# Cross-attention product and quantised FFN on one core: a new order for the first loads

## The chip, the core and the metric

The kernel runs on one core of one Trainium2 chip. The metric is the device time of one execution in microseconds (us). The kernel before takes 979.32 us (median of 3 runs, 978.76 to 981.11). The change touches only the first DMAs of the program and the waits on them.

## The reference

`x` is [2, 1024, 2048] float32, `ctx` is [2, 2048, 2048] float32. Two layers follow each other, each with a residual:

```
x = x + matmul(fake_quant(layernorm(x), s1, z1), fake_quant(ctx, s2, z2))
x = x + ffn(layernorm(x))

fake_quant(v, s, z) = (clip(round(v / s + z), 0, 255) - z) * s

ffn(x): cw   = expand(centroids, codebooks)          # 32 rows of 2048
        soft = softmax(normalised(x @ cw.T) * ln_weight)
        m    = soft > 0.5;  qmask = any over clusters;  cmask = any over tokens
        W    = expand(codes, codebooks)               # 2048 x 2048, from 32 books of 128 x 64
        y    = (x @ W.T + bias) * (qmask x cmask)
```

The inputs that matter here: the four scalars of the quantisation (`s1`, `z1`, `s2`, `z2`, one number each), `ln_weight` (32 numbers), `codes` (int32, [32, 2048], 256 KB), `centroids` (int32, [32, 32], 4 KB), `codebooks` (float32, [32, 128, 64], 1 MB), and the context, 16 MB for each of the two batches.

## The kernel before

The 2048 tokens are 16 tiles of 128 rows. Tiles 0 to 7 are batch 0, tiles 8 to 15 batch 1. The program is written by hand, engine by engine, and every engine runs its own list in order; semaphores join them. SyncE (SP) issues nearly all transfers, in the order of its list, and a wait in that list holds back every transfer behind it.

The context of a batch comes in 16 pieces of 1 MB, `load_ctx(b, k, h)`: k counts 8 row groups, h the left and right half of the columns. For batch 0 the pieces go through four staging buffers, so that pieces of k = 0 and 1 need no wait and each later piece waits until DVE has quantised the piece two groups ahead of it (`c8_ready`). DVE turns a piece into uint8 (`quantise_ctx`, L1321), ACT or DVE widens it to float16 (`widen`, L901 or L1358), and TensorE multiplies.

The first stretch of the program does all of the following:

- Tile 0 of `x` is loaded in two halves of 512 KB (L570), DVE takes its statistics (`bn1`, L1304 and L1308), POOL makes scale and offset from them (`ln1`), ACT quantises it (L871), PE turns it (L1071).
- The four scalars and the 32 layer norm weights are loaded, each broadcast to 128 partitions, into `sv` and `lnw_b` (L585); all five count on one semaphore, `consts_loaded`. DVE waits for all five and then forms reciprocals and products (L1364 to L1369). `lnw_b` is used only much later, in `masks()` (L1521).
- The codes are loaded as int32 (L586), made uint8 by DVE (L1371), stored to a scratch tensor `codes_u8` in DRAM (L591), and the first quarter is read back broadcast over all partitions (`codes0`, L600, 2 MB). The centroids go the same way: load L587, conversion L1373, store L594, read back L598 (128 KB).
- The codebooks are loaded (L588). DVE finds their largest magnitude (L1376), PE spreads it, and DVE splits the codebooks into a high and a low float16 part, `cbh` (L1391) and `cbl` (L1393).
- DVE then quantises the two pieces of k = 0 (L1321), makes the one-hot matrix of the centroids (L1400, needs the read back of L598), and for each later group one-hot matrices of the first codes (L1410, needs `codes0`). PE expands the centroids (L1176) and builds the first weights (L1158), and takes tile 0's products group by group (L1101) as the context comes in.

From about 77 us on tiles 1 to 6 run in a loop, with the context of batch 1 loaded beside them (two pieces per tile), then tiles 7 to 15, and from 340 us on the FFN product (L1270), which is PE's alone.

Of the kernel before, what the change touches and what calls it, by code (L numbers as in the profile page):

```python
# [32 lines left out]
P = 128  # L33
# [7 lines left out]
def wait(engine, semaphore, value):  # L41

    if not (isinstance(value, int) and value <= 0):
        engine.wait_ge(semaphore, value)
# [11 lines left out]
def xattn_ffn(nc, x, ctx, s1, z1, s2, z2, codebooks, bias, lnw, codes, centroids, out):  # L56
# [24 lines left out]
    with ExitStack() as es:  # L81
        def sb(name, shape, dt):
            return es.enter_context(nc.sbuf_tensor(name, shape, dt))

        def sem(name):
            return es.enter_context(nc.semaphore(name))
# [21 lines left out]
        lnw_b = sb("lnw_b", [P, NCL], F32)  # L108
# [66 lines left out]
        def col(i, n=1):  # L175
            return sv[:, i:i + n]

        s1_c, s2_c, z1_c, z2_c = col(0), col(1), col(2), col(3)
# [23 lines left out]


        consts_loaded = sem("consts_loaded")
        cb_loaded = sem("cb_loaded")
        codes_loaded = sem("codes_loaded")
        cent_loaded = sem("cent_loaded")
# [94 lines left out]
        def stage_of(b, k, h):  # L302

            if b == 0:
                return k % 2 * 2 + h, k // 2 + 1
            return h, k + (KP // 2 + 1)
# [259 lines left out]
        def _(sp):  # L566
            def load_x(t, h):

                cols = slice(h * D // 2, (h + 1) * D // 2)
                sp.dma_start(xt[x_at(t)][:, cols], x_v[t.t][:, cols]).then_inc(x_loaded[x_at(t)][h], 16)  # L570

            def load_ctx(b, k, h):

                if b == 0:
                    wait(sp, c8_ready, (k - 2) * 2 + h + 1 if k >= 2 else 0)
                else:
                    first = isinstance(k, int) and k == 0
                    sp.wait_ge(c8_ready, (KP - 2) * 2 + h + 1 if first else (KP + k - 1) * 2 + h + 1)
                i = stage_of(b, k, h)[0]
                sp.dma_start(stage[i], ctx_v[b][k, h]).then_inc(ctx_loaded[i], 16)  # L580

            load_x(Tile(0), 0)
            load_x(Tile(0), 1)
            for c, src in ((s1_c, s1), (s2_c, s2), (z1_c, z1), (z2_c, z2), (lnw_b[:, :], lnw)):
                sp.dma_start(c, src.partition_broadcast(P)).then_inc(consts_loaded, 16)  # L585
            sp.dma_start(codes32, codes).then_inc(codes_loaded, 16)  # L586
            sp.dma_start(cent32, centroids).then_inc(cent_loaded, 16)  # L587
            sp.dma_start(cb32, codebooks.rearrange("c j s -> j c s")).then_inc(cb_loaded, 16)  # L588

            sp.wait_ge(codes8_ready, 1)  # L590
            sp.dma_start(codes_dram.rearrange("b c n -> c b n"),  # L591
                         codes8.rearrange("c (b n) -> c b n", b=OB)).then_inc(codes_stored, 16)
            sp.wait_ge(cent8_ready, 1)
            sp.dma_start(cent_dram, cent8).then_inc(cent_stored, 16)  # L594
            load_ctx(0, 0, 0)
            load_ctx(0, 0, 1)
            sp.wait_ge(cent_stored, 16)
            sp.dma_start(cent8_b, cent_dram.rearrange("c k -> (c k)").partition_broadcast(P)).then_inc(cent_b_loaded, 16)  # L598
            sp.wait_ge(codes_stored, 16)
# [263 lines left out]
        def _(act):  # L863
# [29 lines left out]
            def widen(b, k, h):  # L893
# [6 lines left out]
                cols = slice(h * N // 2, (h + 1) * N // 2)  # L900
                nc.scalar.activation(q2[:, k, :, cols], c8[:, k, :, cols], ACT.Identity, bias=nz2).then_inc(q2_act, 1)  # L901

            act.wait_ge(id32_ready, 1)
            nc.scalar.activation(id16[:, :], id32[:, :], ACT.Copy).then_inc(id16_ready, 1)
            act.wait_ge(scalars, 4)
# [392 lines left out]
        def _(dve):  # L1298
            def bn1(t):

                for n in range(4):
                    if n % 2 == 0:
                        dve.wait_ge(x_loaded[x_at(t)][n // 2], x_times(t) * 16)
                    bn = nc.vector.bn_stats(stats1[:, n, :], xt[x_at(t)][:, n * NB:(n + 1) * NB])  # L1304
                bn.then_inc(st1_done, 1)
                dve.wait_ge(st1_done, t.t + 1)
                nc.vector.memset(fence, 0.0)
                nc.vector.bn_aggr(mv1, stats1[:, :, :]).then_inc(mv1_ready, 1)  # L1308
# [51 lines left out]

            nc.vector.memset(ones_row, 1.0)
            bn1(Tile(0))
            dve.wait_ge(consts_loaded, 16 * 5)
            nc.vector.reciprocal(rs, sv[:, 0:2]).then_inc(scalars, 1)  # L1364
            nc.vector.tensor_tensor(ss, s1_c, s2_c, ALU.mult)
            nc.vector.tensor_scalar(sv[:, 7:9], sv[:, 2:4], -1.0, None, ALU.mult).then_inc(scalars, 1)
# [133 lines left out]
            def link(ins):  # L1500

                links[0] += 1
                ins.then_inc(soft, 1)
                dve.wait_ge(soft, links[0])

            def over(c):
                return c.unsqueeze(2).to_broadcast([P, T, NCL])

            def masks():

                dve.wait_ge(score_kept, T)
                link(nc.vector.tensor_scalar(sm[0], scores[:, :, :], winv, None, ALU.mult))
                link(nc.vector.tensor_reduce(sm_col[0], sm[0], AX.X, ALU.add))
                link(nc.vector.tensor_scalar(sm_col[0], sm_col[0], 1.0 / NCL, None, ALU.mult))
                link(nc.vector.tensor_tensor(sm[1], sm[0], over(sm_col[0]), ALU.subtract))
                link(nc.vector.tensor_tensor(sm[2], sm[1], sm[1], ALU.mult))
                link(nc.vector.tensor_reduce(sm_col[0], sm[2], AX.X, ALU.add))
                nc.vector.tensor_scalar(sm_col[1], sm_col[0], 1.0 / NCL, EPS, ALU.mult, ALU.add).then_inc(soft_var, 1)
                dve.wait_ge(soft_rstd, 1)
                link(nc.vector.tensor_tensor(sm[2], sm[1], over(sm_col[2]), ALU.mult))  # L1520
                link(nc.vector.tensor_tensor(sm[0], sm[2], lnw_b[:, :].unsqueeze(1).to_broadcast([P, T, NCL]), ALU.mult))  # L1521
                link(nc.vector.tensor_reduce(sm_col[0], sm[0], AX.X, ALU.max))
                nc.vector.tensor_tensor(sm[1], sm[0], over(sm_col[0]), ALU.subtract).then_inc(soft_shifted, 1)
                dve.wait_ge(soft_exp, 1)
                link(nc.vector.tensor_reduce(sm_col[0], sm[0], AX.X, ALU.add))
                link(nc.vector.tensor_scalar(sm_col[0], sm_col[0], 0.5, None, ALU.mult))
                link(nc.vector.tensor_tensor(sm[1], sm[0], over(sm_col[0]), ALU.is_gt))
                link(nc.vector.tensor_reduce(tmask[:, :], sm[1], AX.X, ALU.max))
                nc.vector.tensor_reduce(lnw_b[:, :], sm[1].rearrange("p t k -> p k t"), AX.X, ALU.max).then_inc(masks_part, 1)
                nc.vector.tensor_scalar(tokw[:, :], tmask[:, :], winv, None, ALU.mult).then_inc(tok_ready, 1)  # L1530
# [171 lines left out]
```

## Time and profile before

| what | before |
|---|---|
| median of 3 runs | 979.32 us |
| the profiled execution's own time | 982.69 us |
| its span | 980.9 us |
| PE busy | 917.5 us (94%) |
| DVE busy | 657.4 us (67%) |
| ACT busy | 336.1 us (34%) |
| POOL busy | 54.4 us (6%) |
| chain that ended last, PE's share | 71% |
| chain, DMA's share | 11% |
| chain, DVE's share | 10% |
| moved by DMA | 203.95 MB, 208 GB/s over the span |

The span is the time from the first to the last instruction of the profiled execution; 1.8 us of its own time lie around it. Busy times are sums over the whole program. The chain is followed back from the last instruction to what released each step, so that its early part tells what bounds the start. DMA's share of busy time in a window is that of the core's 16 DMA engines; in the early windows it can read a little over 1.

### The profile page before, as it was taken

To read this page: it belongs to the slowest core of one execution; us is meant where nothing else is said; L and a number is where in the kernel's file an instruction comes from. 1 tells how busy PE (TensorE), PEld (TensorE's weight loads), DVE (VectorE), ACT (ScalarE), POOL (GpSimd) and SP (SyncE) were. 2 spreads that over 40 slices of the span, in tenths; PEclk is the share of its full clock that TensorE was granted. 3 is DMA by queue.
4 is the path that set the end of the run, shared out by engine and by line. 5 is a ranking of instruction groups with operands and counts; after the bars stand their busy time and mean duration, and the time that the engine had idled before them with its cause. 6 is when DMAs were issued, how large, how long until landed. Compare 5 with 4: busy or idle time off the path is not lost.

```text
span 980.9 us, 13305 instructions
## 1 busy us (share of the span) xinstructions
PE 917.5 (94%) x5011; PEld 423.5 (43%) x5011; DVE 657.4 (67%) x1038; ACT 336.1 (34%) x416; POOL 54.4 (6%) x158
## 2 busy tenths in 40 slices
PE   0668999999999999999999999999999999999998
PEld 0213555444444454444444444444444444444443
DVE  5788877788767437387888656656648476584733
ACT  2883454486545322223232233331123121221200
POOL 0021110121111010000000000000000000000000
PEclk9989999999999999999999999999999999999999
DMA  7997987836998967588775675253644536445232
GB/s 227 412 343 280 312 311 266 304 137 212 295 276 256 275 237 230 176 241 226 207 208 188 193 250 171 87 182 107 205 151 139 172 89 204 145 157 178 86 109 74
DMA packets 97403, 203.95 MB, mean 208 GB/s; under 512 B 37280, under 2 KB 38560, under 8 KB 92960
## 3 DMA queue, kind: packets, MB, share of 16 engines
q1 hardware_dynamic: 97344, 203.15, 64.4%
q8 instruction: 38, 0.62, 0.2%
q14 instruction: 21, 0.17, 0.1%
HBM read 136.99 MB, written 58.79 MB: 200 GB/s over the span
## 4 chain that ended last, share of the span: by engine, by line
PE 71%; DMA 11%; DVE 10%; issue 4%; ACT 2%; SPq 1%; POOL 1%; DVEq 0%; ACTq 0%; POOLq 0%
PE ps L1270 56%; PE ps L1101 9%; DMA r_ctx<-in_ctx 7%; PE ps L1241 4%; DVE r_big L1321 3%; DVE r_mid L1331 1%; DMA r_mid<-in_ctx 1%; ACT r_q1T L877 1%; DVE r_mid L1343 1%; DMA r_x<-in_L_ffn_codebooks 1%; DVE r_q1T L1549 1%; DVE r_big L1561 1%; DVE stats L1334 1%; DMA r_x<-in_x 1%; DMA r_ctx<-x2T_spill 0%
## 5 line engine op out<-in xcount | busy, mean ns | idle before, releaser
L1101 PE MATMUL ps<-r_big,r_q1T 128*128 128x512 f16 x1024 | 240.6, 390 | 5.9 <-DVE r_mid L1331 2.5
L1270 PE MATMUL ps<-r_big,r_ctx 128*128 128x512 f16 x768 | 169.4, 379 | 0.0
L1101 PEld LDWEIGHTS ps<-r_big,r_q1T 128*128 128x128 f16 x1024 | 99.4, 100 | 127.7 <-issue 16.1
L1270 PEld LDWEIGHTS ps<-r_big,r_ctx 128*128 128x128 f16 x768 | 73.5, 98 | 94.2 <-issue 8.2
L1270 PE MATMUL ps<-r_big,r_x 128*128 128x512 f16 x480 | 104.9, 379 | 0.8 <-issue 0.8
L1270 PE MATMUL ps<-r_big 128*128 128x512 f16 x480 | 104.9, 379 | 0.0
L1270 PE MATMUL ps<-w,r_ctx 128*128 128x512 f16 x384 | 84.5, 379 | 0.2 <-DMA r_ctx<-x2T_spill 0.2
L1021 ACT ACTIVATE r_q1T<-ps 128x512 f32<-128x512 f32 x32 | 18.9, 592 | 170.2 <-PE ps L1270 170.2
L1270 PEld LDWEIGHTS ps<-r_big,r_x 128*128 128x128 f16 x480 | 46.8, 98 | 57.7 <-ACT ps L1004 1.2
L1270 PEld LDWEIGHTS ps<-r_big 128*128 128x128 f16 x480 | 47.0, 98 | 56.6
L1028 ACT ACTIVATE r_big<-ps 128x512 f16<-128x512 f32 x72 | 37.6, 600 | 77.1 <-PE ps L1241 77.1
L1331 DVE SCALAR_TENSOR_TENSOR r_mid<-ps,sv,r_x 128x512 f32<-128x512 f32 x56 | 41.6, 742 | 24.8 <-PE ps L1101 13.0
L883 ACT ACTIVATE r_x<-r_mid,ab 128x2048 f32<-128x2048 f32 x16 | 33.5, 2094 | 70.1 <-POOL ab L838 70.1
L1270 PEld LDWEIGHTS ps<-w,r_ctx 128*128 128x128 f16 x384 | 37.0, 98 | 45.5 <-issue 2.3
L1645 DVE TENSOR_TENSOR r_x<-ps,r_ctx 128x512 f32<-128x512 f32 x16 | 11.0, 688 | 64.1 <-PE ps L1270 64.1
L1304 DVE BATCH_NORM_STATS2 stats<-r_x 128x6 f32<-128x512 f32 x56 | 35.0, 674 | 24.5 <-DMA r_x<-in_x 24.4
L1561 DVE TENSOR_TENSOR r_big<-ps,r_big 128x512 f16<-128x512 f32 x72 | 49.1, 683 | 0.0
L1021 ACT ACTIVATE r_x<-ps 128x512 f32<-128x512 f32 x32 | 19.0, 599 | 85.4 <-PE ps L1270 75.0
L1334 DVE BATCH_NORM_STATS2 stats<-r_mid 128x6 f32<-128x512 f32 x64 | 44.4, 694 | 2.2
L901 ACT ACTIVATE r_big<-r_big,sv 128x2048 f16<-128x2048 uint8 x22 | 43.0, 1994 | 2.9 <-DVE r_big L1321 2.9
L877 ACT ACTIVATE r_q1T<-ps,sv 128x2048 f16<-128x2048 uint8 x16 | 31.5, 1966 | 33.5 <-PE ps L1071 33.5
L1270 PE MATMUL ps<-w,r_x 128*128 128x512 f16 x192 | 42.1, 379 | 0.0
(167 smaller groups left out, 1089.6 us busy)
## 6 DMA issues: line engine op xcount, KB each, us to landing
r_ctx<-in_ctx SPq DMA_DIRECT2D x24, 1024.0 KB, 9.0
r_ctx<-x2T_spill SPq DMA_DIRECT2D x48, 512.0 KB, 4.4
x_spill<-r_mid SPq DMA_DIRECT2D x32, 512.0 KB, 4.6
r_x<-in_x SPq DMA_DIRECT2D x28, 512.0 KB, 5.5
x2T_spill<-r_mid SPq DMA_DIRECT2D x12, 1024.0 KB, 6.2
r_ctx<-x_spill SPq DMA_DIRECT2D x48, 256.0 KB, 3.9
out<-r_ctx SPq DMA_DIRECT2D x48, 256.0 KB, 3.7
r_mid<-codes_u SPq DMA_DIRECT2D x34, 256.0 KB, 5.4
```

The lines of the kernel that those rows point to most:

```text
L877: nc.scalar.activation(q1T[t.odd], ps[:, 4, :].bitcast(U8), ACT.Identity, bias=nz1).then_inc(q1T_ready, 1)
L883: nc.scalar.activation(x2, x1, ACT.Identity, bias=ab2[:, 2:3], scale=ab2[:, 0:1]).then_inc(x2_ready, 1)
L901: nc.scalar.activation(q2[:, k, :, cols], c8[:, k, :, cols], ACT.Identity, bias=nz2).then_inc(q2_act, 1)
L1021: nc.scalar.activation(dst, ps[:, bank(n), :], ACT.Copy, scale=-1.0 if name == "P4" else 1.0).then_inc(y_copied, 1)
L1028: nc.scalar.activation(W[link.to][:, link.k, 0, :], ps[:, link.bank, :], ACT.Copy).then_inc(w_hi, 1)
L1101: return pe.matmul(ps[:, n, :], lhs[:, k, :, e], q2[:, k, e, n * NB:(n + 1) * NB], start=(k == 0 and e == 0), stop=(k == KP - 1 and e == 1))
L1241: mm = pe.matmul(ps[e * SUB:(e + 1) * SUB, link.bank, :], cb[:, 2 * link.books + e, :], hot[link.u % 4][:, e * NB:(e + 1) * NB], start=(li ...
L1270: mm = pe.matmul(ps[:, bank(n), :], x[k][:, v, :], w[:, k, u, :], start=(name == "P4" and k == 0 and i == 0), stop=(k == 7 and i == 2), sk ...
L1304: bn = nc.vector.bn_stats(stats1[:, n, :], xt[x_at(t)][:, n * NB:(n + 1) * NB])
L1331: nc.vector.scalar_tensor_tensor(x1[:, cols], ps[:, n, :], ss, xt[x_at(t)][:, cols], ALU.mult, ALU.add).then_inc(x1_written, 1)
L1334: bn = nc.vector.bn_stats(stats2[:, n, :], x1[:, cols])
L1561: nc.vector.tensor_tensor(w[:, link.k, 1, :], ps[:, link.bank, :], w[:, link.k, 0, :], ALU.subtract).then_inc(w_lo, 1)
```

## The change

Three moves, all in the first loads:

1. The four scalars are issued by ACT, at the head of its list, and no longer by SP. `consts_loaded` counts four transfers.
2. The layer norm weights stay with SP but are issued behind the centroids' store, and have a semaphore of their own, `lnw_loaded`, on which DVE waits in `masks()`.
3. The two context pieces of k = 0 are issued right behind the codebooks, ahead of the stores of the codes and of the centroids.

```diff
@@ sync
             load_x(Tile(0), 0)
             load_x(Tile(0), 1)
-            for c, src in ((s1_c, s1), (s2_c, s2), (z1_c, z1), (z2_c, z2), (lnw_b[:, :], lnw)):
-                sp.dma_start(c, src.partition_broadcast(P)).then_inc(consts_loaded, 16)
             sp.dma_start(codes32, codes).then_inc(codes_loaded, 16)
             sp.dma_start(cent32, centroids).then_inc(cent_loaded, 16)
             sp.dma_start(cb32, codebooks.rearrange("c j s -> j c s")).then_inc(cb_loaded, 16)
+            load_ctx(0, 0, 0)
+            load_ctx(0, 0, 1)
 
             sp.wait_ge(codes8_ready, 1)
             sp.dma_start(codes_dram.rearrange("b c n -> c b n"),
                          codes8.rearrange("c (b n) -> c b n", b=OB)).then_inc(codes_stored, 16)
             sp.wait_ge(cent8_ready, 1)
             sp.dma_start(cent_dram, cent8).then_inc(cent_stored, 16)
-            load_ctx(0, 0, 0)
-            load_ctx(0, 0, 1)
+            sp.dma_start(lnw_b[:, :], lnw.partition_broadcast(P)).then_inc(lnw_loaded, 16)
             sp.wait_ge(cent_stored, 16)
@@ scalar
+            for c, src in ((s1_c, s1), (s2_c, s2), (z1_c, z1), (z2_c, z2)):
+                act.dma_start(c, src.partition_broadcast(P)).then_inc(consts_loaded, 16)
             act.wait_ge(id32_ready, 1)
@@ vector
-            dve.wait_ge(consts_loaded, 16 * 5)
+            dve.wait_ge(consts_loaded, 16 * 4)
@@ vector, masks()
                 link(nc.vector.tensor_tensor(sm[2], sm[1], over(sm_col[2]), ALU.mult))
+                dve.wait_ge(lnw_loaded, 16)
                 link(nc.vector.tensor_tensor(sm[0], sm[2], lnw_b[:, :].unsqueeze(1).to_broadcast([P, T, NCL]), ALU.mult))
```

The head of SP's list before, with the semaphores that a row waits for. `r_x` holds tile 0, the codes and, in its third part, the codebooks; `score_lo` the centroids; `scores` and `r_big` are the read backs of centroids and codes.

```order
1 L570 DMA r_x<-in_x 128x1024 x2
2 L585 DMA sv<-in_L_xattn_x_scale 128x1 x2
3 L585 DMA sv<-in_L_xattn_x_zp 128x1 x2
4 L585 DMA lnw_b<-in_L_ffn_ln_weight 128x32
5 L586 DMA r_x<-in_L_ffn_codes 32x2048
6 L587 DMA score_lo<-in_L_ffn_centroids 32x32
7 L588 DMA r_x<-in_L_ffn_codebooks 128x32x64
8 L591 DMA codes_u<-r_q1T 32x4x512 [waits codes8_ready]
9 L594 DMA centroids_u<-stats 32x32 [waits cent8_ready]
10 L580 DMA r_ctx<-in_ctx 128x2x1024 x2
11 L598 DMA scores<-centroids_u 128x1024 [waits cent_stored]
12 L600 DMA r_big<-codes_u 128x16384 [waits codes_stored]
```

The same stretch of SP's list now:

```order
1 L571 DMA r_x<-in_x 128x1024 x2
2 L585 DMA r_x<-in_L_ffn_codes 32x2048
3 L586 DMA score_lo<-in_L_ffn_centroids 32x32
4 L587 DMA r_x<-in_L_ffn_codebooks 128x32x64
5 L581 DMA r_ctx<-in_ctx 128x2x1024 x2
6 L592 DMA codes_u<-r_q1T 32x4x512 [waits codes8_ready]
7 L595 DMA centroids_u<-stats 32x32 [waits cent8_ready]
8 L596 DMA lnw_b<-in_L_ffn_ln_weight 128x32
9 L598 DMA scores<-centroids_u 128x1024 [waits cent_stored]
10 L600 DMA r_big<-codes_u 128x16384 [waits codes_stored]
```

Five transfers no longer stand between tile 0 and the codes, and the two context pieces have moved from behind both stores to ahead of them; what follows row 10 is as it was.

The head of ACT's list before:

```order
0 L862 UNCONDITIONAL_BRANCH [waits barrier_Pool_Activation_PE_DVE_SP_release]
1 L904 ACT_TABLE_LOAD
2 L904 ACTIVATE id<-id 128x128 [waits id32_ready]
3 L871 ACTIVATE q<-r_x,sv 128x2048 [waits x_right_loaded_even,ln1_ready,x_left_loaded_even,scalars_ready]
4 L877 ACTIVATE r_q1T<-ps,sv 128x2048 [waits q1_turned]
```

And now:

```order
0 L862 UNCONDITIONAL_BRANCH [waits barrier_Pool_Activation_PE_DVE_SP_release]
1 L904 DMA sv<-in_L_xattn_x_scale 128x1 x2
2 L904 DMA sv<-in_L_xattn_x_zp 128x1 x2
3 L906 ACT_TABLE_LOAD
4 L906 ACTIVATE id<-id 128x128 [waits id32_ready]
5 L871 ACTIVATE q<-r_x,sv 128x2048 [waits x_right_loaded_even,ln1_ready,x_left_loaded_even,scalars_ready]
6 L877 ACTIVATE r_q1T<-ps,sv 128x2048 [waits q1_turned]
```

The four issues stand ahead of ACT's table load and of its first wait; nothing else on ACT moves. PE's and POOL's lists are unchanged, and DVE's differs by the one wait.

## Rows read from the trace of the kernel before

**Rows 1.** The page: the span, and the chain's shares by engine.

```profile
span 980.9 us, 13305 instructions
...
PE 71%; DMA 11%; DVE 10%; issue 4%; ACT 2%; SPq 1%; POOL 1%; DVEq 0%; ACTq 0%; POOLq 0%
```

**Rows 2.** The chain that ended last: start us, us, what.

```profile
5.12 9.61 DMA r_x<-in_L_ffn_codebooks
...
35.47 12.78 DMA r_mid<-in_ctx
...
104.08 7.86 DMA r_ctx<-in_ctx
...
229.63 12.09 PE ps L1101 x56
```

**Rows 3.** SP's timeline: start us, us taken, engine, line, transfer, count.

```profile
0.73 0.87 SPq L570 DMA_DIRECT2D r_x<-in_x  x2
1.65 0.90 SPq L585 DMA_DIRECT2D sv<-in_L_xattn_x_scale  x2
...
4.01 0.43 SPq L586 DMA_DIRECT2D r_x<-in_L_ffn_codes  x1
...
5.12 0.87 SPq L588 DMA_DIRECT2D r_x<-in_L_ffn_codebooks  x1
12.14 0.52 SPq L591 DMA_DIRECT2D codes_u<-r_q1T  x1
...
13.18 1.27 SPq L580 DMA_DIRECT2D r_ctx<-in_ctx  x2
15.13 0.35 SPq L598 DMA_DIRECT2D scores<-centroids_u  x1
15.52 0.79 SPq L600 DMA_DIRECT2D r_big<-codes_u  x1
```

**Rows 4.** Windows: us, busy by engine, PE clock, then DMA share and GB/s.

```profile
2.00:3.00 1.00, 0.00 (x0) 0.00 (x0) 0.00 (x0) 0.01 (x1) 0.00 (x0) 1.00 0.96 225
6.00:7.00 1.00, 0.00 (x0) 0.00 (x0) 1.00 (x3) 0.00 (x0) 0.00 (x0) 1.00 0.05 0
8.00:14.00 6.00, 0.00 (x0) 0.00 (x0) 1.82 (x7) 0.31 (x1) 1.10 (x4) 1.00 1.00 213
14.00:15.00 1.00, 0.00 (x0) 0.00 (x0) 0.25 (x1) 0.02 (x1) 0.63 (x4) 1.00 0.75 106
15.00:16.00 1.00, 0.00 (x0) 0.00 (x0) 1.00 (x1) 1.00 (x1) 0.00 (x0) 1.00 0.82 139
21.00:22.00 1.00, 0.00 (x0) 0.00 (x0) 1.00 (x1) 0.39 (x1) 0.00 (x0) 1.00 0.70 244
28.00:54.00 26.00, 17.66 (x84) 5.39 (x81) 20.72 (x23) 24.08 (x18) 0.00 (x0) 0.93 1.02 410
```

**Rows 5.** DVE's timeline; in brackets the idle time ahead and its releaser.

```profile
9.77 0.17 DVE L1364 RECIPROCAL sv<-sv 128x2 f32<-128x2 f32 x1 [2.08 <-DMA lnw_b<-in_L_ffn_ln_weight]
...
10.90 1.22 DVE L1371 CAST r_q1T<-r_x 32x2048 uint8<-32x2048 int32 x1 [0.58 <-DMA r_x<-in_L_ffn_codes]
...
14.75 2.29 DVE L1376 TENSOR_REDUCE wpow<-r_x 128x1 f32<-128x2048 f32 x1 [2.54 <-DMA r_x<-in_L_ffn_codebooks]
...
25.44 0.74 DVE L1400 TENSOR_SCALAR r_q1T<-scores,sv 128x1024 f16<-128x1024 uint8 x1
29.04 1.42 DVE L1410 TENSOR_SCALAR r_x<-r_big,sv 128x1024 f16<-128x1024 uint8 x2 [2.85 <-DMA r_big<-codes_u]
...
48.27 1.35 DVE L1321 TENSOR_SCALAR r_big<-r_mid,sv 128x2048 uint8<-128x2048 f32 x1 [1.23 <-DMA r_mid<-in_ctx]
```

**Rows 6.** ACT's timeline, its first work behind the table load.

```profile
13.25 0.31 ACT L904 ACTIVATE id<-id 128x128 f16<-128x128 f32 x1 [11.23 <-POOL id L810]
```

**Rows 7.** DMA issues of 12 to 30 us: KB each, us to landing.

```profile
codes_u<-r_q1T SPq DMA_DIRECT2D x1, 64.0 KB, 2.8
```

**Rows 8.** DVE's timeline in the masks: the first reader of the weights.

```profile
365.88 0.69 DVE L1521 TENSOR_TENSOR r_big<-r_big,lnw_b 128x512 f32<-128x512 f32 x1
```

More of the change, by code:

```diff
@@ L204, in xattn_ffn @@
         consts_loaded = sem("consts_loaded")
+        lnw_loaded = sem("lnw_loaded")
         cb_loaded = sem("cb_loaded")
```

## The prediction

> **What bounds the kernel now.** I read the page first: the span is 980.9 us, and PE holds 71% of the chain that ended last, DMA 11% [rows 1]. A change to the first loads can act only where the chain is not yet PE's, so the chain in order of time is next. It starts with the codebooks' transfer (5.12 us, 9.61 long), passes through context pieces (at 35.47 a wait of 12.78 on one), and is still made of context pieces at 104 us; at 229.63 it is PE's in runs of 12 us [rows 2]. From there on nothing is tied to a clock time. So if the first stretch ends earlier by d, each later step finds its data earlier by d, and the end moves by d. The question is what d is.
>
> Third view, DMA by windows. From 28 to 54 us the DMA engines are full, 410 GB/s at a share of 1.02 [rows 4]. In that stretch the order of the transfers does not change. DVE waits on context pieces there, 1.23 us at 48.27 [rows 5]. Hence d is the time by which this full stream is shifted, provided that DVE is early by at least as much. What decides is the part before it, where the stream is not full: 0.05 of share in 6 to 7 us, half speed (213 GB/s) for 8 to 14 while the codebooks run, 106 and 139 GB/s in 14 to 16, 244 in 21 to 22 [rows 4].
>
> The sum is made against the profiled execution, 982.69 us (span 980.9 and 1.8 around it); it is 3.4 us above the median of the runs, 979.32. A shift of some us at the start is the same in both.
>
> **The change part by part.**
>
> *Scalars and weights away from SP.* Five issues go from between tile 0 and the codes: the codes' issue moves from 4.01 to 1.65, 2.36 us, and the codebooks' from 5.12 to 2.76 [rows 3]. The data gain at least a part of it. In 6 to 7 us the DMA engines had hardly any work [rows 4] although the codes had been issued at 4.01: the codes stood behind broadcasts that move almost no bytes. With those gone the codes' data can follow tile 0's at about 5.5 us, where they now start at about 7.3 (the stretch from 6 to 7 is empty and the half-speed stretch, the codebooks', begins at 8). Bounds for the codebooks' advance: nothing, if the empty stretch is not the broadcasts' doing, up to 2.9 (the 2.36 of issue and half a microsecond of cheap packets). I take 2.6, since both the issue and the hole say more than 2. Landing then moves from 14.73 (5.12 + 9.61, [rows 2]) to about 12.1.
>
> The Trainium skill weighs this differently. DMA: Bandwidth & Descriptors, section Issuing engines are not separate DMA queues, says that transfers issued by SP and ACT share the same 16 DMA engines and interleave, and that a second issuing engine saves only issue time. By that the part is worth at most the 2.36 us of issue, and the scalars' packets are mixed into tile 0's; the empty microsecond beside queued work says there is a little more to get. The sum would be 0.2 us smaller by the rule.
>
> *Scalars on ACT.* Four issues of 0.45 us (two took 0.90, [rows 3]) end before 3 us, and ACT waits until 13.25 for POOL's identity, 11.23 us idle [rows 6]. It costs nothing. If the scalars landed late they would hold DVE at L1364; before, DVE waited there for the weights until 9.77 [rows 5]; now it should go on as soon as tile 0's statistics end, about 7.7 us. The conversion of the codes (1.22 us) then ends near 9.4 instead of 12.1. By itself this gives nothing, because the store that follows it now waits in the queue.
>
> *DVE's chain from the codebooks.* L1376 starts at 12.1 instead of 14.75; the steps to L1400 (25.44) are a fixed row of work [rows 5], so L1400 would start at 22.8 if the centroids' read back is there, and DVE is ready for `codes0` at about 23.6, against 26.2 before. Before, it waited 2.85 us for `codes0`, until 29.04 [rows 5]. POOL's identity at 13.2 is needed behind L1376, which ends at 14.4, so it is not late.
>
> *Context pieces ahead of the stores.* This is the part with both signs. Before, the two pieces were issued at 13.18, when the codebooks were nearly through; the stream fell to 106 and 139 GB/s in 14 to 16 [rows 4]. Against 410 that loses (820 - 245) / 410 = 1.4 us, which goes. But before, the pieces also covered the round trip through DRAM: while codes and centroids were stored and read back (store issued 12.14, landed 2.8 later [rows 7], read back issued at 15.13 and 15.52 [rows 3]) the DMA engines had 2 MB to move. Now these 2 MB are through before the store moves, and nothing is queued behind it, because SP stands at the wait for it. So a new gap opens.
>
> Times now: codebooks' data end at 14.0 - 2.6 = 11.4. Context, 2.1 MB at 410: 5.1, to 16.5. Store of the codes 64 KB, 0.3 at 213: to 16.8. SP sees it 0.8 later (before, the codebooks' half-speed stretch ended at 14.0 and the centroids' store, right behind, was seen at 15.13, which bounds it by 1.1): 17.6. SP issues the centroids' read back at once and `codes0` 0.4 later. How long from that issue to a full stream: 1.3 us at best, as for tile 0 (issued 0.73, share 0.96 from 2.0), and 2.8 at worst, as for the context (issued 13.18, full at 16.0) [rows 3, 4]. The small packets of the centroids' read back cost 0.5 more, as in 21 to 22. So `codes0` has a full stream from 19.4 to 20.9. Before, that state was reached at 22.0. d = 22.0 minus that: 1.1 to 2.6, middle 1.9. DVE finds `codes0` at 27.1 and has waited since 23.6, 3.5 us, so DVE is early enough and DMA decides.
>
> The Trainium skill's rule against this part: DMA: Bandwidth & Descriptors, section Anatomy of one DMA, gives each transfer a fixed cost of about 2.0 us (measured there on GpSimd's path), mostly the receipt of the last write, and the most of all for writes to HBM. The store's receipt and the read back's start are now uncovered, which by the page, as an estimate, is up to 4 us of empty queue where I have 2.1 to 3.6; d would fall to about 0.7. The trace bounds the receipt at 1.1 us, so I stay with the rows.
>
> *Weights behind the centroids' store.* 16 KB, one issue of 0.43 us in SP's list while SP waits for the store anyway: nothing. Their first reader is at 365.88 [rows 8], and the added wait is long met: nothing, at most a tenth of a microsecond.
>
> *Where it is given back.* After 54 us the chain is DVE's and DMA's in turn, and both are early by 1.9. Nothing new is late there.
>
> Sum: 982.69 - 1.9 = 980.8 for a profiled execution, and 979.32 - 1.9 = 977.4 in the median of runs. 0.3%, what a measurement of this kernel can tell from no change, is 2.9 us, so this likeliest case counts as no change.
>
> **Rivals.**
>
> *A: the gap is short, the shift is the codebooks' whole advance or more.* If the codes' store does not queue behind the context but slips in, `codes0` is issued at about 12 instead of 15.5, and the stream never empties. Then d is the codebooks' 2.6 plus the old loss of 1.4, less some 0.5: 3.5 us, 975.8. For it: before, the store landed in 2.8 us with 1 MB on its way. Against: it landed right behind that 1 MB, so it had stood in line. A short start of 1.3 us with an advance of 2.9 gives 2.9 and ends at the same border. Chance 0.22.
>
> *B: the gap eats the advance; slower.* Place: SP between the store and `codes0`. If the store needs the whole 2.8 us of rows 7 after its turn at 16.8, SP goes on at 19.6; full flow 2.8 later and 0.5 for small packets make 22.9 against 22.0, so 0.9 slower: 980.2. If besides the empty stretch of 6 to 7 us is not the scalars' doing and the codebooks gain nothing, it is up to 3.5 slower, 982.8. It decides once `codes0` lands after 29.04. For it: SP's list now waits with an empty queue. Against: the 1.1 bound on the receipt. Chance 0.13.
>
> *C: the shift is there at 30 us and is lost before PE takes over.* DVE alone holds the chain in parts of 54 to 77 us, and the loop of tiles 1 to 6 waits on both. If the loads find DVE not ready, d is lost: 979.3, no change. Against: every step there is released by another and none by a clock. Chance 0.10.
>
> **How the numbers follow.** Likeliest case, d of 1.1 to 2.6: 0.55, 977.4 (976.7 to 978.2). A 0.22, B 0.13, C 0.10. The range of 975.4 to 980.2 takes in A, C and B's milder part, and a scatter of half a microsecond in a median. Faster by over 0.3% is A and the upper tip of the likeliest: 0.24. Slower by over 0.3% needs B's outer end: 0.04. The rest, 0.72, is within 0.3%.
>
> **What would show it.** Right: codebooks landing near 12.1; no empty stretch at 6 to 7; context full from 11.4 to 16.5; a dip in the DMA share at 17 to 19; read back of the codes issued near 18.0 instead of 15.52; L1410 (its line moves by two) starting near 27.1; the tile loop earlier by the same amount. Wrong: if SP's store wait ends before 15 the answer is A; if `codes0` lands at 29 or later it is B; if L1410 is early but the first step of tile 1's loop is not, C.

## The result and the profile after

The changed kernel takes 981.85 us (median of 20 runs, 978.9 to 983.82), the kernel before 978.12 us (median of 20, 975.8 to 981.89): the ratio is 1.0035, 95% interval 1.0027 to 1.0043. It is slower by about 3.4 us. I had forecast 977.4.

| what | after |
|---|---|
| median of 20 runs | 981.85 us |
| the profiled execution's own time | 982.64 us |
| its span | 980.8 us |
| PE busy | 912.8 us |
| DVE busy | 657.3 us |
| ACT busy | 336.0 us |
| POOL busy | 54.4 us |

The work is the same. The two profiled executions have nearly the same time (982.69 before, 982.64 after), although the medians differ by 3.7. A profiled execution is one draw: the kernel before, profiled once more, took 981.07 us, and the fastest kernel below was profiled at 980.91 with a median of 975.62. So times are compared by the timed runs, and the profiles are read for where things stand in the first 80 us. The one place where later rows are read says so.

The page of the kernel after, span and the chain's shares, to be held against [rows 1]:

```profile
span 980.8 us, 13306 instructions
...
PE 72%; DVE 9%; DMA 9%; issue 4%; ACT 3%; SPq 2%; POOL 1%; DVEq 0%; ACTq 0%; POOLq 0%
```

The chain that ended last, kernel after, its longest early pieces (start us, us, what):

```profile
3.75 9.52 SPq L581
14.60 7.12 DMA centroids_u<-stats
21.74 4.77 DMA scores<-centroids_u
```

This is the new head of the chain. In [rows 2] it began with the codebooks' load. Now SP spends 9.52 us in issuing the first of the two context pieces, then the small store of the centroids takes 7.12 us, then its read back 4.77. The 2 MB of context stand in front of the store.

The timelines of SP and of ACT's queue, kernel after:

```profile
0.73 0.90 ACTq L904 DMA_DIRECT2D sv<-in_L_xattn_x_scale  x2
0.73 0.87 SPq L571 DMA_DIRECT2D r_x<-in_x  x2
1.65 0.42 SPq L585 DMA_DIRECT2D r_x<-in_L_ffn_codes  x1
...
2.85 0.86 SPq L587 DMA_DIRECT2D r_x<-in_L_ffn_codebooks  x1
3.75 10.16 SPq L581 DMA_DIRECT2D r_ctx<-in_ctx  x2
...
13.96 0.60 SPq L592 DMA_DIRECT2D codes_u<-r_q1T  x1
...
21.74 0.34 SPq L598 DMA_DIRECT2D scores<-centroids_u  x1
22.12 0.43 SPq L600 DMA_DIRECT2D r_big<-codes_u  x1
```

Against [rows 3], the issues of codes and codebooks are 2.36 and 2.27 us earlier, as forecast. But the codes' store is issued 1.82 later (13.96 against 12.14), and the codes' read back 6.60 later (22.12 against 15.52).

DVE's timeline, kernel after (idle time ahead and its releaser in brackets):

```profile
6.75 1.29 DVE L1306 BATCH_NORM_STATS2 stats<-r_x 128x6 f32<-128x512 f32 x2 [5.77 <-DMA r_x<-in_x]
9.59 1.29 DVE L1306 BATCH_NORM_STATS2 stats<-r_x 128x6 f32<-128x512 f32 x2 [1.56 <-DMA r_x<-in_x]
...
12.00 0.17 DVE L1366 RECIPROCAL sv<-sv 128x2 f32<-128x2 f32 x1 [0.82 <-DMA sv<-in_L_xattn_x_zp]
...
15.15 2.29 DVE L1378 TENSOR_REDUCE wpow<-r_x 128x1 f32<-128x2048 f32 x1 [1.39 <-DMA r_x<-in_L_ffn_codebooks]
...
31.92 1.42 DVE L1412 TENSOR_SCALAR r_x<-r_big,sv 128x1024 f16<-128x1024 uint8 x2 [4.63 <-DMA r_big<-codes_u]
```

Tile 0 itself is late: its halves arrive at 6.75 and 9.59, where the statistics of the kernel before had all run by 7.4. The codebooks land at 15.15, not at 12.1, and `codes0` at 31.92, 2.9 later than in [rows 5].

Windows of the kernel after (busy by engine, PE clock, DMA share, GB/s):

```profile
2.00:5.00 3.00, 0.00 (x0) 0.00 (x0) 0.00 (x0) 1.28 (x1) 0.00 (x0) 1.00 0.60 134
6.00:8.00 2.00, 0.00 (x0) 0.00 (x0) 1.25 (x2) 0.00 (x0) 0.00 (x0) 1.00 0.93 233
14.00:16.00 2.00, 0.00 (x0) 0.00 (x0) 0.85 (x1) 0.31 (x1) 1.58 (x6) 1.00 0.88 181
20.00:22.00 2.00, 0.00 (x0) 0.00 (x0) 1.96 (x2) 1.78 (x1) 0.00 (x0) 1.00 0.43 140
22.00:24.00 2.00, 0.00 (x0) 0.00 (x0) 2.00 (x2) 0.00 (x0) 0.00 (x0) 1.00 0.17 46
28.00:54.00 26.00, 16.74 (x117) 5.98 (x114) 18.81 (x20) 21.95 (x16) 0.00 (x0) 0.93 1.02 411
```

Two holes stand out. One is at the very start, where tile 0 now comes at 134 GB/s. The same window before:

```profile
2.00:5.00 3.00, 0.00 (x0) 0.00 (x0) 0.19 (x1) 0.01 (x1) 0.00 (x0) 1.00 0.94 299
```

The other is at 20 to 24, where the stream falls to 140 and 46 GB/s. From 28 us on the stream is as full as in [rows 4]. It runs the same order of transfers, later.

### The profile page after: what moved, and what is told of

Its sections match the earlier page's. It is cut to its first block, busy times and chain, and to the rows that moved or that the text cites. A ratio compares the mean times of both kernels' runs of the same rounds, so it can differ in the third digit from the quotient of the medians.

```text
span 980.8 us, 13306 instructions
## 1 busy us (share of the span) xinstructions
PE 912.8 (93%) x5011; PEld 421.9 (43%) x5011; DVE 657.3 (67%) x1038; ACT 336.0 (34%) x416; POOL 54.4 (6%) x158
## 4 chain that ended last, share of the span: by engine, by line
PE 72%; DVE 9%; DMA 9%; issue 4%; ACT 3%; SPq 2%; POOL 1%; DVEq 0%; ACTq 0%; POOLq 0%
PE ps L1272 56%; PE ps L1103 10%; DMA r_ctx<-in_ctx 5%; PE ps L1243 4%; DVE r_big L1323 2%; DMA r_x<-in_x 2%; DVE r_mid L1333 2%; DVE r_mid L1345 1%; ACT r_q1T L877 1%; ACT r_big L901 1%; SPq L581 1%; DVE stats L1336 1%; DVE r_q1T L1552 1%; DVE r_big L1564 1%; DMA centroids_u<-stats 1%
## 5 line engine op out<-in xcount | busy, mean ns | idle before, releaser
L1103 PE MATMUL ps<-r_big,r_q1T 128*128 128x512 f16 x1024 | 236.4, 385 | 4.8 <-ACT r_q1T L877 2.0
L1272 PE MATMUL ps<-w,r_big 128*128 128x512 f16 x192 | 42.1, 379 | 0.0
```

The costliest lines, as they stand in the source:

```text
L1103: return pe.matmul(ps[:, n, :], lhs[:, k, :, e], q2[:, k, e, n * NB:(n + 1) * NB], start=(k == 0 and e == 0), stop=(k == KP - 1 and e == 1))
L1272: mm = pe.matmul(ps[:, bank(n), :], x[k][:, v, :], w[:, k, u, :], start=(name == "P4" and k == 0 and i == 0), stop=(k == 7 and i == 2), sk ...
```

## The experiments

Two causes are to be told apart, and each has its own move in the change. Traffic: the scalars' small packets, issued by ACT, get in among tile 0's and delay it and all that stands behind. Store: the codes' and centroids' stores queue behind 2 MB, and their round trip through DRAM then has nothing to cover it. Each run below is told with its median, its ratio to the kernel before on the same chip, and the start of the first one-hot of the codes, which shows when `codes0` has landed (29.04 before, 28.70 in the second profile of before). The ratio is estimated over all runs of both kernels and can differ from the quotient of the two medians by 0.001; a gain or loss in us is the ratio's, where nothing else is said.

**The context alone ahead.**

```diff
+            load_ctx(0, 0, 0)     # right behind the codebooks
+            load_ctx(0, 0, 1)
             sp.wait_ge(codes8_ready, 1)
...
-            load_ctx(0, 0, 0)     # behind both stores
-            load_ctx(0, 0, 1)
```

> The two context pieces alone move ahead of the codes' and centroids' stores; scalars and weights stay in SP's list where they were. Store theory (the store queues behind 2 MB and the trip through DRAM is then uncovered): tile 0's statistics end at 7.7 us and the codebooks land at 14.7 as before, the read back of the codes is issued near 20 instead of 15.5, and L1410 starts at 30 to 31 instead of 29.0; 1 to 2 us slower than before. Traffic theory alone (what hurt was ACT's small packets among tile 0's): the store is seen at about 15 and the time is that of before within 0.5 us.

Measured: 980.85 us, ratio 1.0017 (1.0007 to 1.0028), 1.7 us slower. SP and DVE in that run:

```profile
6.04 7.50 SPq L580 DMA_DIRECT2D r_ctx<-in_ctx  x2
...
21.71 0.43 SPq L600 DMA_DIRECT2D r_big<-codes_u  x1
...
31.43 1.42 DVE L1410 TENSOR_SCALAR r_x<-r_big,sv 128x1024 f16<-128x1024 uint8 x2 [4.93 <-DMA r_big<-codes_u]
```

Tile 0 is as before (statistics gathered at 7.46). The store theory holds by itself, and its size was a little too small: the read back is issued at 21.71, 1.7 later still than I expected, the one-hot starts at 31.43 where I had 30 to 31, and DVE waits 4.93 us for it.

**The scalars alone on ACT** (with the weights late; the context behind the stores).

```diff
-            for c, src in (... the four scalars and the weights ...):   # SP, ahead of the codes
-                sp.dma_start(c, src.partition_broadcast(P)).then_inc(consts_loaded, 16)
+            for c, src in ((s1_c, s1), (s2_c, s2), (z1_c, z1), (z2_c, z2)):   # ACT, at its head
+                act.dma_start(c, src.partition_broadcast(P)).then_inc(consts_loaded, 16)
```

> The four scalars are issued by ACT and the weights behind the centroids' store, with the context pieces where they were, behind both stores. Traffic theory: the 512 packets of 4 bytes share the DMA engines with tile 0, whose statistics end near 11 us instead of 7.7, the scalars land near 12, the codebooks at 15 in spite of an issue 2.3 us earlier, the codes' store is issued near 14; L1410 starts 0.5 to 1.5 us later than before and the time is 0.5 to 2 us longer. Store theory alone: the codebooks land near 12.5 and the time is 1.5 to 2.5 us shorter than before.

Measured: 981.38 us, ratio 1.0014 (1.0004 to 1.0025), 1.4 us slower; one-hot at 30.37. The window of tile 0 in this run, and DVE:

```profile
2.00:5.00 3.00, 0.00 (x0) 0.00 (x0) 0.00 (x0) 1.28 (x1) 0.00 (x0) 1.00 0.61 139
```

```profile
9.72 1.29 DVE L1306 BATCH_NORM_STATS2 stats<-r_x 128x6 f32<-128x512 f32 x2 [1.60 <-DMA r_x<-in_x]
...
15.26 2.29 DVE L1378 TENSOR_REDUCE wpow<-r_x 128x1 f32<-128x2048 f32 x1 [1.32 <-DMA r_x<-in_L_ffn_codebooks]
```

The traffic theory holds as well, in each of its numbers. The two moves cost 1.7 and 1.4 us; together 3.1, of the change's 3.4. Each of the three has an interval of about 1 us to either side, so that this shows that both moves cost something, and not that the costs simply add.

**The weights alone late.** 

> The layer norm weights alone move behind the centroids' store; the scalars stay on SP ahead of the codes. Both theories: one issue of 0.43 us and 128 small packets less ahead of the codes: codebooks land 0.4 to 0.9 us earlier (13.8 to 14.3), the time is 0 to 1 us shorter. If it is longer, the position of the weights behind the store costs something that neither theory has.

```diff
-            for c, src in ((s1_c, s1), (s2_c, s2), (z1_c, z1), (z2_c, z2), (lnw_b[:, :], lnw)):
+            for c, src in ((s1_c, s1), (s2_c, s2), (z1_c, z1), (z2_c, z2)):
...
+            sp.dma_start(lnw_b[:, :], lnw.partition_broadcast(P)).then_inc(lnw_loaded, 16)   # behind the centroids' store
```

Measured: 978.83 us, ratio 0.9992 (0.9981 to 1.0003), one-hot at 28.32. It may be the forecast fraction of a microsecond, but the interval holds no change too. The codebooks landed at 15.01, not earlier: that part is a miss. The move is harmless.

**The scalars on SP, behind the codebooks.** DVE converts codes and centroids before it waits for the scalars; the weights are late and the context behind the stores.

```diff
             sp.dma_start(cb32, codebooks.rearrange("c j s -> j c s")).then_inc(cb_loaded, 16)
+            for c, src in ((s1_c, s1), (s2_c, s2), (z1_c, z1), (z2_c, z2)):
+                sp.dma_start(c, src.partition_broadcast(P)).then_inc(consts_loaded, 16)
```

> SP issues tile 0, codes, centroids, codebooks, then the four scalars; weights behind the centroids' store; DVE converts codes and centroids before it waits for the scalars; context pieces behind the stores as before. Traffic theory: small packets no longer stand ahead of or beside anything that is waited for; tile 0's statistics end at 7.7, codes and codebooks land 2 to 2.5 us earlier (codebooks at 12.2 to 12.7), L1410 starts about 2 us earlier, the time is 1.5 to 2.5 us shorter than before. If instead the empty stretch of 6 to 7 us is a start-up time of the DMA engines that has nothing to do with the small packets, the codebooks land at 14.5 and the time does not change.

Measured: 979.26 us, ratio 1.0 (0.999 to 1.0011), one-hot at 28.27: a miss, no gain. SP and DVE:

```profile
2.75 0.88 SPq L587 DMA_DIRECT2D r_x<-in_L_ffn_codebooks  x1
3.67 6.41 SPq L589 DMA_DIRECT2D sv<-in_L_xattn_x_scale  x2
10.12 0.91 SPq L589 DMA_DIRECT2D sv<-in_L_xattn_x_zp  x2
...
14.84 0.17 DVE L1370 RECIPROCAL sv<-sv 128x2 f32<-128x2 f32 x1 [5.61 <-DMA sv<-in_L_xattn_x_zp]
```

Its codebooks landed 9.4 us after their issue at 2.75, at 12.15: my step for the codebooks is right when nothing small stands ahead of or beside tile 0. But the scalars came in only at 14.84, and the DMA engines moved 37 GB/s in 11 to 12 us and nothing in 12 to 13. The empty stretch of [rows 4] had moved to behind the codebooks, so it goes with the scalars.

**The four scalars as four numbers, spread by PE.** ACT loads each into one partition, 4 packets instead of 512, and PE multiplies them with a row of ones; weights late, context behind the stores.

```diff
+            for i, src in enumerate((s1, s2, z1, z2)):                       # ACT
+                act.dma_start(s_row[0:1, i:i + 1], src.partition_broadcast(1)).then_inc(consts_loaded, 16)
+            pe.wait_ge(consts_loaded, 16 * 4)                                # PE
+            pe.matmul(s_col, ones_row, s_row[:, :], start=True, stop=True).then_inc(consts_spread, 1)
+            nc.vector.tensor_copy(sv[:, 0:4], s_col).then_inc(consts_there, 1)   # DVE
```

> ACT loads each of the four scalars as one number into one partition (4 packets of 4 bytes instead of 512) and PE spreads them with a row of ones; weights behind the centroids' store, context behind the stores. Packet theory (a scalar's broadcast costs the DMA engines about 0.6 us wherever it stands, four of them 2.4): tile 0's statistics end at 7.7 us, the codebooks land near 12.2 as in the run with the scalars behind them, with no empty stretch before or after; codes' read back issued near 12.5, L1410 starts at 25 to 26.5; 2.5 to 4 us shorter than before. If what delayed things was ACT's issuing (a second queue) and not the count of packets, tile 0 is late again (statistics at 11) and the time is 1 to 2 us longer.

Measured: 976.08 us, ratio 0.9975 (0.9959 to 0.999), 2.4 us faster than before, just under the least that I expected; the codes' read back came a microsecond later than expected, at 13.56. ACT, SP and DVE:

```profile
0.73 0.76 ACTq L909 DMA_DIRECT2D s_row<-in_L_xattn_x_scale  x2
...
13.56 0.52 SPq L605 DMA_DIRECT2D r_big<-codes_u  x1
...
26.55 1.42 DVE L1422 TENSOR_SCALAR r_x<-r_big,sv 128x1024 f16<-128x1024 uint8 x2 [2.62 <-DMA r_big<-codes_u]
```

and its window of tile 0:

```profile
2.00:5.00 3.00, 0.00 (x0) 0.00 (x0) 0.00 (x0) 1.28 (x1) 0.00 (x0) 1.00 0.95 285
```

ACT issues as many transfers at the same moment as in the change, yet tile 0 comes at 285 GB/s. So what hurt is not the second queue but the 512 small packets. This is the first kernel here that beats both.

**The same with the context ahead of the stores.**

```diff
             sp.dma_start(cb32, codebooks.rearrange("c j s -> j c s")).then_inc(cb_loaded, 16)
+            load_ctx(0, 0, 0)
+            load_ctx(0, 0, 1)
```

> The run before it with the context pieces ahead of the stores: the change's third move without the small packets. Store theory: the store queues behind 2 MB, is seen near 18 us instead of 12.5, the read back starts uncovered, L1410 starts 2 to 3 us later than in the run with the context behind, time 1.5 to 2.5 us longer than that one. My blind sum (gap of 2.1 to 3.6 us, here against no old loss) would give 0.5 to 2. If the order does not matter once the small packets are gone: equal within 0.5 us.

Measured: 979.39 us, ratio 1.0002 (0.9991 to 1.0014). Against the run with the context behind that is 2.6 us more by the ratios and 3.3 by the medians, at or above the top of what I expected, and it eats the whole gain. DVE and the windows:

```profile
29.08 1.42 DVE L1422 TENSOR_SCALAR r_x<-r_big,sv 128x1024 f16<-128x1024 uint8 x2 [4.64 <-DMA r_big<-codes_u]
```

```profile
16.00:20.00 4.00, 1.32 (x10) 1.04 (x10) 3.43 (x8) 1.97 (x1) 0.00 (x0) 1.00 0.48 178
20.00:22.00 2.00, 0.00 (x0) 0.00 (x0) 2.00 (x2) 0.00 (x0) 0.00 (x0) 1.00 0.46 118
22.00:24.00 2.00, 0.00 (x0) 0.00 (x0) 1.78 (x3) 0.00 (x0) 0.00 (x0) 1.00 0.97 373
```

Within them:

```profile
18.40:19.80 1.40, 0.00 (x0) 0.00 (x0) 1.36 (x2) 0.93 (x1) 0.00 (x0) 1.00 0.00 0
19.80:21.40 1.60, 0.00 (x0) 0.00 (x0) 1.60 (x2) 0.00 (x0) 0.00 (x0) 1.00 0.32 76
```

From 16 to 24 us a full stream of 410 GB/s would move 3.28 MB; these windows hold 0.71 + 0.24 + 0.75 = 1.69. That is 3.9 us of stream lost. The same windows with the context behind:

```profile
16.00:20.00 4.00, 1.12 (x9) 0.84 (x9) 3.64 (x8) 1.97 (x1) 0.00 (x0) 1.00 0.85 298
20.00:22.00 2.00, 0.00 (x0) 0.00 (x0) 2.00 (x3) 0.00 (x0) 0.00 (x0) 1.00 1.03 393
22.00:24.00 2.00, 0.00 (x0) 0.00 (x0) 1.93 (x3) 0.00 (x0) 0.00 (x0) 1.00 0.99 426
```

These hold 2.83 MB, 1.1 us lost. The difference, 2.8 us, is close to the 2.6 (3.3 by medians) in the time and to the 2.5 by which the one-hot is later.

**ACT's broadcasts twice.** As the run with the scalars on ACT, and four more broadcasts into a spare tile.

```diff
+            for i, src in enumerate((s1, s2, z1, z2)):
+                act.dma_start(spare[:, i:i + 1], src.partition_broadcast(P)).then_inc(spare_loaded, 16)
```

> ACT issues the four broadcasts and then four more of the same kind into a spare tile (1024 packets of 4 bytes instead of 512 on ACT's queue; context behind the stores, weights late). Packet theory: tile 0 loses again about as much as with the first 512 if they are still running beside it: second half at 11 to 13 instead of 9.7, codebooks landing at 16.5 to 18 instead of 15.3, L1410 1 to 2.5 us later than in the run with 512, time 1 to 2.5 us longer than that. If the cost is one of opening a second queue, the same as with 512.

Measured: 980.3 us, ratio 1.0009 (0.9995 to 1.0023), one-hot at 30.58 (30.37 with 512 packets). This fell: the second half of tile 0 came at 9.43 (9.72 with 512 packets), the codebooks at 15.56 (15.26), and the time is not longer. The second four were issued from 2.72 on, but ACT's queue had moved only 381 packets by 8 us and still moved them between 9 and 15: most of the second 512 ran beside the codebooks, where they cost 0.3 us at the landing and nothing that the time shows. So a count of packets is not the price; what they stand beside matters.

**The broadcasts on ACT once tile 0 has landed.**

```diff
+            act.wait_ge(x_loaded[0][0], 16)
+            act.wait_ge(x_loaded[0][1], 16)
             for c, src in ((s1_c, s1), (s2_c, s2), (z1_c, z1), (z2_c, z2)):
                 act.dma_start(c, src.partition_broadcast(P)).then_inc(consts_loaded, 16)
```

> ACT issues the four broadcasts only once both halves of tile 0 have landed (near 6.2 us); DVE converts the codes before it waits for the scalars; weights late, context behind the stores. Feed theory (small packets keep the DMA engines short of work only where they are fed among large ones that the engines could take faster; beside the codebooks' 1 KB packets, which keep the engines full by themselves, they cost little, as the second four of the doubled run): tile 0's statistics end at 7.8 us, the codebooks land at 12.2 to 12.8, the scalars near 11, L1410 starts at 26 to 27, 2 to 3 us shorter than before. Packet-count theory (512 packets cost 2.4 us of DMA wherever they stand): codebooks at 14.5 to 15, time within 1 us of before.

Measured: 977.87 us, ratio 0.9984 (0.997 to 0.9999), 1.6 us faster than before. Queues and DVE:

```profile
6.48 1.29 DVE L1308 BATCH_NORM_STATS2 stats<-r_x 128x6 f32<-128x512 f32 x2 [0.40 <-DMA r_x<-in_x]
6.54 0.87 ACTq L906 DMA_DIRECT2D sv<-in_L_xattn_x_scale  x2
...
13.15 0.17 DVE L1372 RECIPROCAL sv<-sv 128x2 f32<-128x2 f32 x1 [3.80 <-DMA sv<-in_L_xattn_x_zp]
13.62 2.28 DVE L1380 TENSOR_REDUCE wpow<-r_x 128x1 f32<-128x2048 f32 x1
...
25.74 1.42 DVE L1414 TENSOR_SCALAR r_x<-r_big,sv 128x1024 f16<-128x1024 uint8 x2 [0.68 <-DMA r_big<-codes_u]
```

As with the scalars behind the codebooks, DVE converts the codes first. The same 512 packets from the same queue now leave tile 0 alone, and the codebooks land 9.6 us after their issue at 2.75, at 12.35. It is their place beside tile 0 that cost, and not their number. What remains is that the scalars themselves arrive only at 13.15, 2 us later than I expected, and DVE could have begun the codebooks at 12.35. Though issued from 6.54, their packets did not move before 10 us, and 553 of the queue's 576 (the 512 and those that count the transfers) moved in 11 to 12, when the codebooks were nearly through; so this run does not price them beside the codebooks, the doubled run does. The one-hot starts earliest of all (25.74), but the gain is no larger than in the run with PE (1.6 against 2.4 us, with intervals that overlap). DVE waited only 0.68 us for `codes0` there, so it is nearly the later one; that this is the reason is not shown.

**The weights later still.** The run with PE, the weights behind the context of k = 1.

```diff
-            sp.dma_start(lnw_b[:, :], lnw.partition_broadcast(P)).then_inc(lnw_loaded, 16)   # ahead of the centroids' read back
+                if k == 1:
+                    sp.dma_start(lnw_b[:, :], lnw.partition_broadcast(P)).then_inc(lnw_loaded, 16)
```

> The run with PE spreading the scalars, with the weights issued behind the context pieces of k = 1 instead of between the centroids' store and its read back. If SP's own issuing holds the read back there (weights took 0.60 us of SP ahead of it), the codes' read back is issued 0.5 us earlier and the time is 0 to 0.6 us shorter than in that run; if SP was waiting for the store anyway, no change.

Measured: 977.53 us, ratio 0.9984 (0.9969 to 0.9999), 1.6 us faster than before. The codes' read back was issued at 13.30 instead of 13.56 and the one-hot started at 26.71 instead of 26.55. The intervals overlap with those of the run with PE; no gain over that run is shown, and the place of the weights is not worth a thought.

**One piece of the context ahead, one behind.**

```diff
             sp.dma_start(cb32, codebooks.rearrange("c j s -> j c s")).then_inc(cb_loaded, 16)
+            load_ctx(0, 0, 0)
...
-            load_ctx(0, 0, 0)     # behind both stores
             load_ctx(0, 0, 1)
```

> The run with PE spreading the scalars, with one of the two 1 MB context pieces ahead of the stores and one behind. Store theory: the store waits 2.5 us for one piece and the other then covers the round trip, so the read back of the codes is issued near 16 us (13.6 with both behind, 19.2 with both ahead) but its data still follow a full stream: L1410 at 26.5 to 27.5 and the time at most 1 us longer than with both behind. If what costs is only that the store is late, half the 3.3 us: 1.6 longer.

Measured: 975.62 us, ratio 0.9965 (0.9951 to 0.9978), 3.4 us faster than before and the fastest here, if by little: its interval overlaps with that of the run with both behind. SP and DVE:

```profile
16.55 0.43 SPq L605 DMA_DIRECT2D r_big<-codes_u  x1
...
26.12 1.42 DVE L1422 TENSOR_SCALAR r_x<-r_big,sv 128x1024 f16<-128x1024 uint8 x2 [1.95 <-DMA r_big<-codes_u]
```

The read back is issued 3.0 us later than with both behind (13.56), and yet `codes0` lands 0.4 earlier. So the later store cost nothing here, where 1 MB was queued behind it. The cost of the change's third move is the empty queue: with both pieces ahead nothing is left to run during the round trip.

**The kernel before once more.** 

> The kernel before, unchanged, for a second profile: the first profiled execution took 982.69 us where its runs have a median of 978 to 979. I expect L1410's first start at 29.0 within 0.5 us again, and the start of tile 9's turn (ACT L877 at 227.08 in the first profile) 2 to 4 us earlier, that is, the difference lies in the loop of 77 to 200 us and not in the first 30.

Measured: 981.07 us in the profiled execution; one-hot at 28.70. The second expectation fell: tile 9's turn stood at 227.09, the same as 227.08 in the first profile. The difference of 1.6 us between the two executions arises behind that point, so it has nothing to do with the first loads.

## Why the prediction was wrong

**What bounds the kernel: borne out by the times, not by single profiles.** The order of things was that a shift of the full stream goes through to the end. Over all the kernels the starts of the first one-hot and the times move together, with ratios good to about 0.001:

| kernel | first one-hot, us | ratio to before |
|---|---|---|
| scalars on ACT once tile 0 has landed | 25.74 | 0.9984 |
| scalars by PE, one piece ahead | 26.12 | 0.9965 |
| scalars by PE | 26.55 | 0.9975 |
| scalars by PE, weights later still | 26.71 | 0.9984 |
| scalars on SP behind the codebooks | 28.27 | 1.0 |
| weights alone late | 28.32 | 0.9992 |
| before | 28.70 and 29.04 | 1 |
| scalars by PE, both pieces ahead | 29.08 | 1.0002 |
| scalars alone on ACT | 30.37 | 1.0014 |
| scalars on ACT twice | 30.58 | 1.0009 |
| context alone ahead | 31.43 | 1.0017 |
| the change | 31.92 | 1.0035 |

From the second row to the last it is 5.8 us at the one-hot and, with 0.1% being 1 us, 6.9 in the time. It is not exact in between.

Within one execution the shift is harder to follow. The turns of tile 1 and of tile 9, before and after (ACT's timeline):

```profile
73.15 1.95 ACT L877 ACTIVATE r_q1T<-ps,sv 128x2048 f16<-128x2048 uint8 x1
227.08 1.97 ACT L877 ACTIVATE r_q1T<-ps,sv 128x2048 f16<-128x2048 uint8 x1
```

```profile
75.22 1.96 ACT L877 ACTIVATE r_q1T<-ps,sv 128x2048 f16<-128x2048 uint8 x1
227.62 1.97 ACT L877 ACTIVATE r_q1T<-ps,sv 128x2048 f16<-128x2048 uint8 x1
```

The change is 2.9 us late at the one-hot, 2.1 at tile 1 and only 0.5 at tile 9, and its profiled execution took no longer than that of before. The kernel with the scalars behind the codebooks has tile 9's turn at 223.60, 3.5 us early, and no gain in its median. So the loop of tiles 1 to 6 can take back or add some microseconds in a single execution, and how the shift travels from 32 us to the end is not shown. Rival C, a shift lost on the way, is refuted as the answer, since the medians did move, but not as a part of it.

**"Scalars on ACT: it costs nothing": wrong, and the step that failed first and weighs most.** I priced the issues on ACT and took the packets for free, although the same prediction blamed these packets for the empty stretch at 6 to 7 us. Moving them did not remove them; it put them beside tile 0, whose rate fell from 299 to 134 GB/s in 2 to 5 us. The wait at L1364 was to end at 7.7 and ended at 12.0.

**"Codebooks advance by 2.6": wrong in the change** (landed at 15.15, 0.4 later than before), **right in itself.** With four packets instead of 512 they are read at 12.49, with the scalars behind them they landed at 12.15. My lower bound was no advance, from the thought that the broadcasts might not cause the stretch; a loss to tile 0 was not in the bounds. Its price alone is 1.4 us in the time, where I had a gain. The kernel of my sum, with the codebooks on time and both pieces ahead, is the one with the scalars by PE at 1.0002: the change is 3.2 us slower than that, which is this step. That kernel loses 0.2 us against before where my sum gained 1.9; these 2.1 us are the next step. Together they are the 5.3 us between forecast and result.

**The gap behind the context: right in place, too late and at its upper end in size.** I had the engines through with context and store at 16.8, SP going on at 17.6 and a full stream for `codes0` from 19.4 to 20.9. In the run that has my starting point (codebooks on time, both pieces ahead) the engines still moved 273 GB/s in 17 to 18 us and stopped only near 18.4, about 1.5 us later than I had; 0.4 of that is the codebooks. SP went on at 18.83 (the centroids' read back; L605 at 19.21 is the codes'), 0.4 us after the last data, so my bound of 1.1 us for the store's receipt held. Then nothing moved until 19.8, and the centroids' read back, for which I had half a microsecond, kept the engines at 76 GB/s until 21.4. The stream was full from about 22, 3.2 us after the issue, where I had 1.8 to 3.3. So the gap's length was within my bounds at their upper end, and what the sum had too small was the time at which it begins. The 3.9 us of stream lost in 16 to 24 hold the slow read back too; with it my 2.1 to 3.6 are 2.6 to 4.1.

The Trainium skill's rule that I had set aside (DMA: Bandwidth & Descriptors, section Anatomy of one DMA, a fixed cost of about 2 us per transfer, measured there on GpSimd's path and mostly the write receipt) I had counted twice, for up to 4 us of empty queue. The trace does not bear that out: the queue was empty for 1.4 us, the store's receipt and the read back's start together, which is less than one such cost.

In the changed kernel the same gap follows 2 us later, at 20 to 24. In 14 to 28 us a full stream would move 5.74 MB. The kernel before moved 4.63, the kernel after 3.66: 2.7 and 5.1 us lost. The difference of 2.4 is most of the 2.9 by which `codes0` is late; the rest arose before 14 us, where tile 0 and the codebooks came late. What the change was to win back, the old dip of 14 to 16 us, it won in part: 181 GB/s there against 106 and 139.

**The rivals.** What came is rival B in its place and sign: SP held with an empty queue, codebooks no earlier, and 3.4 us where its outer end was 3.5. I gave it 0.13 and its outer end 0.04. Its sign, `codes0` landing at 29 or later, was met at 31.92. That its number fits is luck in part. It had the codebooks gain nothing because the empty stretch was not the scalars' doing; the runs show that it was, and that the codebooks gained nothing because the packets now stood beside tile 0, a cause that no rival named. Rival A fell by its sign: SP's wait for the store ended at 21.74 and not before 15, so the store did stand behind the context.

## What to carry to other kernels

A transfer of a few bytes broadcast to all partitions was not free here: its price went by what stood beside or behind it in the first microseconds, on either queue. Loading each number once and spreading it on the chip was the cure. When a store must be read back, look at what is queued behind the store, and not only at how early it is issued: with 1 MB behind it the round trip cost nothing that the time shows, and with 2 MB ahead and nothing behind it cost 2.6 us. And when a sum blames an object for a stall, ask where the object goes when it is moved.

## What the runs showed of the hardware

- Broadcasts of 4 bytes to 128 partitions on SP leave the DMA engines nearly empty for about 2 us, ahead of the codebooks (four, and the weights' behind them: 45 GB/s in 6 to 8 us, kernel before) or behind them (four: 37 GB/s and nothing in 11 to 13). From ACT beside tile 0 they halve its rate (134 against 299 GB/s); beside the codebooks a second 512 packets cost 0.3 us (15.56 against 15.26). The Trainium skill says that a second issuing engine only saves issue time (DMA: Bandwidth & Descriptors, section Issuing engines are not separate DMA queues); here it cost tile 0 more than 2 us. What the two queues share that makes it so, no run tells: the feeding of the packets is my guess, not shown.
- An issue can hold the queue for long. SP stood 10.16 us in issuing two context pieces behind the codebooks, 6.41 in issuing two of the scalars there, and 1.27 where the codebooks were nearly through (kernel before, [rows 3]).
- The codes' store was seen complete 7.6 us after its issue with 2 MB of context ahead of it (kernel after), against 2.8 with the codebooks ahead [rows 7]. The wait was in the line: with both pieces ahead and the scalars by PE, the last data moved near 18.4 us and SP went on at 18.83.
